# The query exponentials in PSUM, the sums of x on GpSimd, and chunks of 8, 8, 12, 20 and 16 blocks

### What is the reference?

```python
Wh = x @ W                                   # x: 8192 x 128, W: 128 x 128
e  = leaky_relu((Wh @ a2)[:, None] + (Wh @ a1)[None, :], 0.2)
attention = softmax(where(adj > 0, e, -1e9), axis=1)    # adj: 8192 x 8192 int32
h = elu(attention @ Wh)
out = layernorm(x + h)                       # 8192 x 128 float32
```

### What was edited?

`r` moves from SBUF to two PSUM banks, written by TensorE as raw scores and turned into exponentials in place. The accumulators take three banks a set in place of four and three. The seven adds and the fold over x go from VectorE to GpSimd, each add as soon as its pieces of x have landed. The last two chunks are of 20 and 16 blocks in place of 16 and 20, with the loads of x, the scores, the exponents and the spreads moved to match. A merge is called four steps after its chunk's end in place of six. The buffers of the last stage take other banks, and the last tiles are in the order 4, 5, 6, 7. The computation is the same.

```diff
-CHUNKS = [T, 8, 12, 16, 20]
+CHUNKS = [T, 8, 12, 20, 16]
...
-X_PIECES += [(3, 4 * k, 4 * k + 4, 14 + 2 * k) for k in range(4)]
-X_PIECES += [(4, 4 * k, 4 * k + 4, (30, 32, 34, 36, 37)[k]) for k in range(5)]
+X_PIECES += [(3, 4 * k, 4 * k + 4, (14, 16, 17, 19, 20)[k]) for k in range(5)]
+X_PIECES += [(4, 4 * k, 4 * k + 4, (34, 36, 38, 40)[k]) for k in range(4)]
...
-MERGE_LAG = 6
+MERGE_LAG = 4
...
-LAST_TILES = (4, 5, 7, 6)
-BANKS = [(0, 2), (2, 4), (4, 7), (7, 8)]
-UNITS = [(0, 2), (2, 4), (4, 6), (7, 8), (6, 7)]
+LAST_TILES = (4, 5, 6, 7)
+UNITS = [(0, 2), (2, 4), (4, 6), (6, 7), (7, 8)]
...
-SCORE_AFTER = {2: [2], 4: [3], 8: [4], 10: [5], 11: [6], 16: [7], 18: [8], 20: [9], 22: [10],
-               32: [11], 34: [12], 36: [13], 38: [14], 39: [15]}
-ARGS_AFTER = {6: 1, 14: 2, 25: 3, 42: 4}
-SUM_AFTER = {12: 1, 24: 2, 27: 3, 29: 4, 40: 5, 43: 6, 45: 7}
-X_FOLD_AFTER = 47
-X_MEAN_AFTER = 49
-BASE_AFTER = 52
+SCORE_AFTER = {2: [2], 4: [3], 8: [4], 10: [5], 11: [6], 15: [7], 17: [8], 18: [9], 20: [10], 21: [11],
+               36: [12], 38: [13], 40: [14], 42: [15]}
+ARGS_AFTER = {6: 1, 14: 2, 25: 3, 45: 4}
+X_MEAN_AFTER = 50
+BASE_AFTER = 53
...
-SPREAD_AFTER = {4: 1, 11: 2, 22: 3, 39: 4}
+SPREAD_AFTER = {4: 1, 12: 2, 22: 3, 43: 4}
...
-        r = sb("r", [P, NQ])
...
-        acc_a = ctx.enter_context(nc.psum_tensor("acc_a", [P, 4, 512], F32))
+        acc_a = ctx.enter_context(nc.psum_tensor("acc_a", [P, 3, 512], F32))
         acc_b = ctx.enter_context(nc.psum_tensor("acc_b", [P, 3, 512], F32))
-        spare = ctx.enter_context(nc.psum_tensor("spare", [P, 512], F32))
...
+        r_ps = ctx.enter_context(nc.psum_tensor("r_ps", [P, 2, HQ], F32))
+        r = r_ps[:, :, :].rearrange("p h q -> p (h q)")
...
+            for k in range(1, NB // T):
+                for piece in (0, 1) if k == 1 else ():
+                    pool.wait_ge(s_x[piece], 16)
+                for piece in (2 * k, 2 * k + 1):
+                    pool.wait_ge(s_x[piece], 16)
+                if k >= 2:
+                    pool.wait_ge(s_xa, k - 1)
+                nc.gpsimd.tensor_tensor(x_acc[:, :, :], x_all[:, 0:T, :] if k == 1 else x_acc[:, :, :],
+                                        x_all[:, k * T:k * T + T, :], ALU.add).then_inc(s_xa, 1)
+            pool.wait_ge(s_xa, NB // T - 1)
+            after(nc.gpsimd.tensor_tensor(x_acc[:, 0:4, :], x_acc[:, 0:4, :], x_acc[:, 4:8, :], ALU.add))
+            after(nc.gpsimd.tensor_tensor(x_acc[:, 0:2, :], x_acc[:, 0:2, :], x_acc[:, 2:4, :], ALU.add))
+            nc.gpsimd.tensor_tensor(x_sum[:, :], x_acc[:, 0, :], x_acc[:, 1, :], ALU.add).then_inc(s_xs, 1)
...
-                nc.scalar.activation(r[:, q], sq_ps[half], ACT.Exp, scale=SLOPE, bias=g_bias[:, :]).then_inc(s_re, 1)
+                nc.scalar.activation(r[:, q], r[:, q], ACT.Exp, scale=SLOPE, bias=g_bias[:, :]).then_inc(s_re, 1)
...
-                if i in SUM_AFTER:
-                    sum_x(SUM_AFTER[i])
-                if i == X_FOLD_AFTER:
-                    dve.wait_ge(s_xa, NB // T - 1)
-                    after(nc.vector.tensor_tensor(x_acc[:, 0:4, :], x_acc[:, 0:4, :], x_acc[:, 4:8, :], ALU.add))
-                    after(nc.vector.tensor_tensor(x_acc[:, 0:2, :], x_acc[:, 0:2, :], x_acc[:, 2:4, :], ALU.add))
-                    nc.vector.tensor_tensor(x_sum[:, :], x_acc[:, 0, :], x_acc[:, 1, :], ALU.add).then_inc(s_xs, 1)
...
@@ def spread(c) @@
-                if c == 0:
-                    pe.wait_ge(s_const, 1)
-                nc.tensor.matmul(spread_ps, sk_max[:, c:c + 1].to_broadcast([P, P]), ident[:, :],
+                if c >= 2:
+                    pe.wait_ge(s_merge, c - 1)
+                nc.tensor.matmul(spread_ps[c], sk_max[:, c:c + 1].to_broadcast([P, P]), ident[:, :],
...
@@ the paired steps @@
+                if i == FULL:
+                    pe.wait_ge(s_merge, NC - 2)
+                if i == FULL + PAIRS:
+                    pe.wait_ge(s_merge, NC - 1)
```

More of the change, by code:

```diff
@@ L22 @@
 X_PIECES += [(2, 4 * k, 4 * k + 4, (6, 8, 9)[k]) for k in range(3)]
-X_PIECES += [(3, 4 * k, 4 * k + 4, 14 + 2 * k) for k in range(4)]
-X_PIECES += [(4, 4 * k, 4 * k + 4, (30, 32, 34, 36, 37)[k]) for k in range(5)]
-X_COUNT = [sum(piece[0] <= c for piece in X_PIECES) for c in range(NC)]
+X_PIECES += [(3, 4 * k, 4 * k + 4, (14, 16, 17, 19, 20)[k]) for k in range(5)]
+X_PIECES += [(4, 4 * k, 4 * k + 4, (34, 36, 38, 40)[k]) for k in range(4)]
 DOT_SLOTS = 4
-MERGE_LAG = 6
+MERGE_LAG = 4
 ADJ_SLOTS = 12
@@ L37 @@
 BY_TILE = 4
-LAST_TILES = (4, 5, 7, 6)
-BANKS = [(0, 2), (2, 4), (4, 7), (7, 8)]
-UNITS = [(0, 2), (2, 4), (4, 6), (7, 8), (6, 7)]
+LAST_TILES = (4, 5, 6, 7)
+UNITS = [(0, 2), (2, 4), (4, 6), (6, 7), (7, 8)]
+LAST_PLACE = [(0, 0), (0, 1), (1, 0), (1, 1), (0, 0), (0, 1), (1, 0), (2, 0)]
 NU = len(UNITS)
@@ L143, in build @@
         shift = sb("shift", [P, T])
-        acc_a = ctx.enter_context(nc.psum_tensor("acc_a", [P, 4, 512], F32))
+        acc_a = ctx.enter_context(nc.psum_tensor("acc_a", [P, 3, 512], F32))
         acc_b = ctx.enter_context(nc.psum_tensor("acc_b", [P, 3, 512], F32))
-        spare = ctx.enter_context(nc.psum_tensor("spare", [P, 512], F32))
[L150 to L161, removed]
+        r_ps = ctx.enter_context(nc.psum_tensor("r_ps", [P, 2, HQ], F32))
+        r = r_ps[:, :, :].rearrange("p h q -> p (h q)")
+        acc_set = [acc_a if (NC - 1 - c) % 2 == 0 else acc_b for c in range(NC)]
+        k_key_ps = acc_a[:, 0, 0:D]
+        k_qry_ps = acc_a[:, 1, 0:P]
+        warm_ps = acc_a[:, 2, 0:P]
+        xt_ps = [acc_b[:, half, :] for half in range(2)]
+        spread_ps = [acc_b[:, 2, 0:P]] + [acc_set[c][:, 2, 0:P] for c in range(1, NC)]
+        x_mean_ps = acc_a[:, 2, 0:D]
+        st_ps = [bank[:, 0:2 * P].rearrange("p (t d) -> p t d", d=P) for bank in (acc_a[:, 2, :], r_ps[:, 0, :])]
+        h_ps = [acc_a[:, i, 0:2 * D].rearrange("p (t d) -> p t d", d=D) for i in range(2)]
         def place(c, t):
-            if in_a[c]:
-                return next((n, t - lo) for n, (lo, hi) in enumerate(BANKS) if lo <= t < hi)
-            return t // 3, t % 3
+            if c < NC - 1:
+                return acc_set[c], t // 3, t % 3
+            return (acc_a, acc_b)[t // (T // 2)], *LAST_PLACE[t]
         def acc(c, t):
-            bank, k = place(c, t)
-            return (acc_a if in_a[c] else acc_b)[:, bank, k * E:(k + 1) * E]
+            at, bank, k = place(c, t)
+            return at[:, bank, k * E:(k + 1) * E]
         def chunk_of(i):
@@ L179, in parts_of @@
             six = flat[:, 0:6 * E].rearrange("p (k n) -> p k n", k=2)
[L180 to L184, removed]
+            return [(six, acc_set[c][:, 0:2, 0:3 * E]), (flat[:, 6 * E:8 * E], acc_set[c][:, 2, 0:2 * E])]
         s_wa = sem("wT_and_a_loaded")
@@ L430, in exponents @@
                 dve.wait_ge(s_spread, c + 1)
-                after(nc.vector.reduce_max(kmax[:, c:c + 1], spread_ps, AX.X))
+                after(nc.vector.reduce_max(kmax[:, c:c + 1], spread_ps[c], AX.X))
                 if c == 0:
@@ L470, in merge @@
                 last.then_inc(s_merge, 1)
[L472 to L476, removed]
             score(0)
@@ L535, in sums @@
                 dve.wait_ge(s_acc, n + 1)
-                bank, k = place(NC - 1, lo)
-                new = acc_a[:, bank, k * E:(k + hi - lo) * E].rearrange("p (t e) -> p t e", e=E)
+                at, bank, k = place(NC - 1, lo)
+                new = at[:, bank, k * E:(k + hi - lo) * E].rearrange("p (t e) -> p t e", e=E)
                 nc.vector.tensor_tensor(s[:, lo:hi, :], merged[:, lo:hi, :], new, ALU.add)\
@@ L658, in product @@
                 return nc.tensor.matmul(acc(c, t), lhs, z_all[:, j, :],
-                                        start=j == START[c] and place(c, t)[1] == 0, stop=j == END[c] - 1,
+                                        start=j == START[c] and place(c, t)[2] == 0, stop=j == END[c] - 1,
                                         skip_group_check=True)
@@ L682, in query_scores @@
                 pe.wait_ge(s_xq, half + 1)
-                nc.tensor.matmul(sq_ps[half], k_qry[:, :], xq_t[:, half * HQ:half * HQ + HQ],
+                nc.tensor.matmul(r_ps[:, half, :], k_qry[:, :], xq_t[:, half * HQ:half * HQ + HQ],
                                  start=True, stop=True).then_inc(s_sq, 1)
@@ L703, in _ @@
                         pe.wait_ge(s_merge, c - 1)
-                    if c == 1:
-                        pe.wait_ge(s_re, 2)
                 for t in range(T):
@@ L715, in transposes @@
                 pe.wait_ge(s_s, n + 1)
-                if n == 0:
-                    pe.wait_ge(s_merge, NC - 1)
                 if n >= 2:
```

### What did one profiled run look like?

The page is one execution under the profiler, slowest core; times in us unless marked ns, Lnnn a source line. Parts: engine busy times, 40 slices in busy tenths (PEclk is TensorE's granted clock), DMA queues, the critical chain, the costliest instruction groups (busy, mean ns, idle before and its releaser), DMA issues.

```text
span 148.3 us, 3072 instructions; the slowest of 8 cores (147.3 to 148.3 us)
## 1 busy us (share of the span) xinstructions
PE 134.3 (91%) x1102; PEld 127.9 (86%) x1102; DVE 125.5 (85%) x305; ACT 100.1 (68%) x179; POOL 0.9 (1%) x9
## 2 busy tenths in 40 slices
PE   7989999899999998999999999999999999996630
PEld 7748889889899997999998999899999999995510
DVE  0478797779999599999988899999999999965572
ACT  3268685688687687786475778599999738124552
POOL 2000000000000000000000000000000000000000
PEclk9999999999999999999999999999999999999965
DMA  3799999999999999999999999999999970000112
GB/s 40 246 296 316 321 352 323 315 344 328 323 333 290 319 293 333 346 317 290 311 333 336 343 301 325 293 351 349 323 321 340 330 259 31 0 0 0 40 35 71
DMA packets 12543, 38.61 MB, mean 260 GB/s; under 512 B 1392, under 2 KB 2288, under 8 KB 12528
## 3 DMA queue, kind: packets, MB, share of 16 engines
q1 hardware_dynamic: 12528, 38.41, 80.5%
HBM read 37.88 MB, written 0.52 MB: 259 GB/s over the span
## 4 chain that ended last, share of the span: by engine, by line
PE 58%; DVE 15%; DMA 12%; SPq 7%; issue 4%; ACT 2%; DVEq 0%
PE acc_a L658 35%; PE acc_b L658 20%; DMA adj<-adjT 12%; DVE wts L443 5%; SPq L261 5%; SPq L247 2%; DVE z_all L468 2%; DVE dot L421 2%; DVE x_acc L475 2%; PE acc_b L731 1%; PE acc_b L721 1%; DVE x_all L552 1%; DVE stats L576 1%; DVE x_all L561 1%; ACT mask L302 1%
## 5 line engine op out<-in xcount | busy, mean ns | idle before, releaser
L302 ACT ACTIVATE mask<-adj 128x1024 bf16<-128x1024 int32 (+1 forms) x65 | 66.9, 1033 | 23.7 <-DMA adj<-adjT 23.3
L658 PE MATMUL acc_a<-z_all,wts 128*128 128x129 f32 x640 | 75.7, 277 | 2.4 <-DVE wts L443 1.9
L658 PEld LDWEIGHTS acc_a<-z_all,wts 128*128 128x128 f32 x640 | 73.0, 192 | 4.4 <-issue 2.7
L443 DVE SCALAR_TENSOR_TENSOR wts<-r,u,mask 128x1024 f32<-128x1024 f32 (+1 forms) x50 | 61.0, 1238 | 7.4 <-ACT mask L302 6.9
L658 PE MATMUL acc_b<-z_all,wts 128*128 128x129 f32 x384 | 45.7, 277 | 1.6 <-DVE wts L443 1.5
L658 PEld LDWEIGHTS acc_b<-z_all,wts 128*128 128x128 f32 x384 | 43.9, 192 | 3.4 <-issue 2.8
L319 ACT ACTIVATE z_all<-x_all,z_all 128x128 f32<-128x128 f32 x64 | 24.0, 387 | 0.0
L451 DVE SCALAR_TENSOR_TENSOR wts<-r,u,mask 128x512 f32<-128x512 f32 x32 | 21.5, 747 | 0.0
L421 DVE SCALAR_TENSOR_TENSOR dot<-x_all,k_key 128x128 f32<-128x128 f32 x64 | 14.8, 286 | 1.6 <-DMA x_all<-x 1.6
L475 DVE TENSOR_TENSOR x_acc<-x_acc,x_all 128x1024 f32<-128x1024 f32 x6 | 7.3, 1219 | 0.0
L363 ACT ACTIVATE x_all<-x_all 128x256 f32<-128x256 f32 (+1 forms) x5 | 1.9, 374 | 6.6 <-DVE x_all L552 5.5
(11 more groups left out here) (62 smaller groups left out, 53.7 us busy)
## 6 DMA issues: line engine op xcount, KB each, us to landing
adj<-adjT SPq DMA_DIRECT2D x64, 512.0 KB, 17.7
x_all<-x SPq DMA_DIRECT2D x16, 256.0 KB, 16.8
out<-x_all SPq DMA_DIRECT2D x3, 128.0 KB, 2.0
out<-x_all SPq DMA_DIRECT2D x2, 64.0 KB, 1.8
wa_t<-WTa SPq DMA_DIRECT2D x1, 65.0 KB, 2.4
w_in<-W SPq DMA_DIRECT2D x1, 64.0 KB, 17.2
```

What stands on the lines that cost most here:

```text
L302: return nc.scalar.activation(mask[:, i % MASK_SLOTS, lo:hi], adj[:, i % ADJ_SLOTS, lo:hi], ACT.Relu, scale=OPEN)
L443: return nc.vector.scalar_tensor_tensor(out=wts[:, i % W_SLOTS, lo:hi], in0=r[:, lo:hi], scalar=u[:, i:i + 1], in1=mask[:, i % MASK_SLOTS, ...
L658: return nc.tensor.matmul(acc(c, t), lhs, z_all[:, j, :], start=j == START[c] and place(c, t)[1] == 0, stop=j == END[c] - 1, skip_group_ch ...
```

### How fast was the old version?

| what | value |
| --- | --- |
| time, median of 2 runs | 150.62 us (150.54 to 150.7) |
| span of the profiled execution | 148.3 us |
| TensorE busy | 134.3 us, 91% |
| VectorE busy | 125.5 us, 85% |
| ScalarE busy | 100.1 us, 68% |
| GpSimd busy | 0.9 us, 1% |
| DMA queue of the loads | 38.41 MB, 80.5% of 16 engines' span |

### What was expected?

TensorE was taken to bound the kernel, alone from block 41 and delayed by VectorE before it. From 150.6 us, less 1.2 and 2.4 for the sums, plus 0.3 for chunk order: 147.3 us, range 144.8 to 150.8 us.

### Did it help?

The kernel now needs 1.0% more time.

| kernel | median | runs | ratio to the kernel before |
| --- | --- | --- | --- |
| before | 150.61 us (150.25 to 151.27) | 10 | |
| after | 151.89 us (151.19 to 153.24) | 11 | 1.0104 (95% interval 1.0067 to 1.014) |

The change made the kernel about 1% slower, outside the range of the prediction. The profiled execution has a span of 149.6 us, where that of before has 148.3 us. Ratios leave out executions in which the cores of one die ran at a lower granted clock or the time was over 1.5% above the kernel's fastest, and medians in microseconds keep them, so a ratio can differ from the quotient of two medians.

The account below looks back on a forecast made before the run.

Parts of the forecast that it names:

- What the sums are worth on VectorE, put at 3.6 us, all of it ahead of block 41: Five sums, about 6.1 us, leave VectorE before block 41; 1.2 us and 2.4 us of that were counted as gain.
- The step that 4.1 us of TensorE's idle time would shrink by 2.4 us, and block 13 come 1.2 us sooner: Blocks 13 to 41: TensorE lost 4.1 us to a late VectorE, 2.4 us recoverable; 1.2 us more gained before block 13.
- The reason given for a discount: Before block 41, the rest of the 6.1 us is held by the merge awaiting TensorE and adjacency arriving no earlier.
- That the adds on GpSimd cost VectorE nothing: VectorE beside GpSimd's adds: the forecast sum has no term for any slowdown there.
- the way to the other side: GpSimd adds slow weights by a third or more; with denser scores TensorE starves: 152.0 us; 0.08 for over 2% slower.
- That reading r from PSUM costs nothing: VectorE's reads of r: counted as nothing, since the merge reads PSUM at about the pace of its width.
- 0.3 us for the order of the chunks: Steps 14 to 21: new chunk sizes move one piece of x and its scores there, which may cost 0.3 us.
- TensorE alone from block 41 on (93.27 us), and the sums behind it worth nothing: From 93.27 us to the last stage the chain of waits is TensorE alone; sums after block 41 are off it.

### Why was the prediction wrong?

The main cause of the measured outcome: GpSimd's adds held up VectorE operations that read two tensors from SBUF, for up to as long as an add lasts. The same adds, moved to steps in which VectorE makes only weights and merges, gave a ratio of 0.9942 to the kernel before; where the change puts them it was 1.0226, on chips where the kernel before takes 148.6 us. The scores took 21.8 us in the changed kernel and 14.7 us with the adds moved.

The Trainium skill states this as a rule ("SBUF — State Buffer", section "Who interferes with whom"): a VectorE operation with two SBUF inputs contends with a GpSimd instruction that reads SBUF. A VectorE operation in a mode that uses both of its ports contends with GpSimd as well; the one that comes first has the shared pair of ports for its whole instruction, and the other is blocked. The traces agree: scores (two SBUF inputs) were held for up to 2.2 us, and so were the exponents of a chunk, f_arg (a tensor_tensor) for up to 2.2 us and u_arg and b_arg (tensor_scalar) for 2.1 us, while weights with r in PSUM and merges from PSUM kept their times beside adds that ran back to back.

Point by point:

- **What the sums are worth on VectorE, put at 3.6 us, all of it ahead of block 41.** The step that 4.1 us of TensorE's idle time would shrink by 2.4 us, and block 13 come 1.2 us sooner, was mis-sized. With the sums left out altogether and nothing else changed, the kernel took 0.9915 of its time, 1.3 us less. Nor did the gain come where it was put: of two kernels without holds, one with the sums on VectorE and one with them on GpSimd at other times, the second started block 13 0.5 us sooner and block 41 only 0.2 us sooner (medians of eight cores). The reason given for a discount was right, adjacency that arrives no sooner, but it takes more: the weights' wait for masks rose from 6.9 to 9.6 us with the sums left out. Even without any conflict the change could not have given 2%.
- **That the adds on GpSimd cost VectorE nothing.** This step failed. It was named as the way to the other side, with a chance of 0.08 for a slowdown beyond 2%, and was looked for at the wrong place: in the weights, slowed by a third. That it was given the figure of 152.0 us, and 151.9 us came, is luck. The weights were unharmed (1235 ns against 1238), because the change put r in PSUM. The scores and exponents of a chunk still have all their tensors in SBUF. They are short, 0.28 and 0.23 us, and yet a hold costs up to the length of the add, 2.37 us, and not a fraction of their own. In the profiled execution of the changed kernel the slowest core was held for 9.2 us, nearly the 9.9 us that had been taken off.
- **That reading r from PSUM costs nothing.** Right: with r in PSUM, the new banks and the new order the kernel took 1.0050 times the old one, and with the new order alone 1.0057. It is more than free: with r left in SBUF and the adds on GpSimd the kernel took 1.0418 times the old one, and single weights 3.01 us.
- **0.3 us for the order of the chunks.** Right in sign and too small: alone it measured 0.57% (0.25 to 0.89), 0.85 us.
- **TensorE alone from block 41 on (93.27 us), and the sums behind it worth nothing.** The chain showed TensorE alone, but TensorE was not at its full pace there. With the sums on VectorE the cores took 55.1 to 55.9 us from block 41 to the end, and 53.9 to 54.5 us with the adds on GpSimd at other times. That 1.4 us is nearly all of the difference between these two kernels (ratios of 1.0050 and 0.9942). So the term that was put at nothing is the larger part of what the sums are worth. With the adds moved, TensorE is busy without a gap from 60 to 120 us, and from there on nothing more given to VectorE in that stretch would shorten the kernel. What holds cost ahead of block 28, the first of the fourth chunk, is paid at the end: on the two cores of one execution that differed most, block 28 was 4.62 us apart and the end 4.8 us.

The sum by what was measured: -1.3 us for the sums, +0.85 for the order, nothing for PSUM, is -0.4 us; measured with the adds moved, 0.9942, is -0.9 us (-1.5 to -0.3). The holds turn it into +1.3 us in the first comparison, and +3.3 us on one of the chips of the experiments, where the kernel before takes 148.6 us. Why the holds weigh more there is not settled. Each add starts when its piece of x has landed, and which operation it meets differs from core to core: in one execution the scores took 16.9 us on the core that ended at 145.2 us and 21.9 us on the one that ended at 150.0 us. The slowest of the eight cores sets the time.

### What carries over to other kernels?

Before work goes to GpSimd, list the VectorE operations that will run beside it by their inputs: one input in PSUM is safe (if it is a two-tensor operation), two in SBUF or a plain fp32 tensor_scalar in SBUF is not, and each meeting costs up to a whole GpSimd instruction, however short the VectorE operation is. If the work can wait, tie it by a semaphore to a stretch that has only safe operations: here such waits ahead of three of the seven adds were worth 2.9%. Count what the freed engine can do with its room: here VectorE then waited longer for masks, and 1.3 us was all that the room of 9.9 us of sums gave. A hold shows as busy time, not as a wait, so compare the maximum of a group with its median (2491 ns against 283 for the scores here), on several cores.

### What was not expected of the hardware?

- The clamp of r, a tensor_scalar of 128x512 in place, took 428 ns in SBUF and 695 ns in PSUM. The Trainium skill ("VectorE: DVE Perf Modes", section "Why PSUM operands drop a tier") says that a PSUM operand rules out the mode that reads with both SBUF ports; the two times agree with it.
- An add of 128x1024 float32 took 2.37 us on GpSimd and 1.22 us on VectorE, 1.94 times as long; back to back on GpSimd the adds start 2.53 us apart. The Trainium skill ("GPSIMD Engine Reference", section 3.1, "Elementwise — side-by-side cycle accounting") has 1.96 for 2,048 elements; the ratio here agrees, at 1,024.
- GpSimd is held as well: with r in SBUF six of its adds took 3.02 us in the mean on the slowest core, the longest 3.51 us, against 2.38 us with r in PSUM.
- A hold goes on to other engines. On the slowest core of one execution ScalarE stood 4.87 us for exponents, and the masks with it, 2.1 us of it for one held b_arg.
